# One transformer layer on one core: VectorE's step order in the projections, and the hand-over from attention to the experts

## The chip, the core and the metric

The kernel runs on one core of a Trainium2 chip. The metric is the device time of the program in microseconds. Three runs of the kernel before gave 1630.04, 1630.38 and 1631.72 us; the median is 1630.38 us.

The core has TensorE (PE), VectorE (DVE), ScalarE (ACT), GpSimd (POOL) and SyncE (SP). Each works through its own instructions in order and waits on semaphores. SP does no arithmetic here: it issues DMA transfers, and an issue that stands behind a waiting one waits too.

## The reference

The inputs are x (2 x 2048 x 512, float32) and the weights of one layer.

```
xn  = layernorm(x)
c   = layernorm_L(xh @ Wdkv.T) * g + b          # 16 heads, latent size 128
s   = (xh @ Wq @ Wuk.T) @ c.T / sqrt(128)       # causal mask, softmax
oh  = softmax(s) @ (c @ Wuv) @ Wo_h.T
attn = oh.reshape(...) @ Wo.T + bo
ffn = mean over the top 2 of 8 experts of relu(xn @ expert_w[e] + expert_b[e])
out = x + attn + ffn
```

## The kernel before, in words

The program runs in stages.

**Set-up**, to about 43 us: weights are loaded, folded and split into 16-bit high and low parts.

**Projections**, about 43 to 212 us. There are 32 tiles of 128 tokens. A chunk is four tiles; two batches take turns, so the loop body holds eight tiles (`PER_IT`), p = 0 to 7, and the fourth and last round is written out after the loop. `run_tiles` calls `step` on every engine. A step works on several tiles at once, at fixed distances ahead (`ahead_tile(i, p, o, more)` is the tile o places ahead): the keys and values of tile n, the queries of n+2 (`QUERIES_AHEAD`), the transposition of n+3, the normalised rows of n+4 (`ROWS_AHEAD`), and the statistics of x eight tiles ahead. VectorE's step before is: L963 normalises tile n+4 (`xn`); L971 and L976 make the variance of each head's latent; L978 the low half of the queries; L888 the statistics of x (in `means`; one tile, or the last two of a chunk followed by the aggregate L893); L989 the reciprocal `rs` that POOL needs for its product (L602); L995 the low half of the keys; and once per chunk the gate logits and their top 2 (L1003 to L1017). Once per chunk the step begins with L959, the reciprocal `rs4` of the root that ScalarE takes (L744, in `spread`) of the aggregated variances. ScalarE's step is: L759 the high half of `xn` (after L963), L765 the high half of the queries, L772 the transposed tile, L779 the root for L989, L785 the high half of the keys (before L995), L789 the values, L752. TensorE's matmuls on the transposed tile (L1221 and on) wait for L772.

**Attention**, about 212 to 1286 us: 32 heads. The last head's denominators and inverses go through DRAM by SP's queue; `scale` (L1103) on VectorE, `high_part` (L834) on ScalarE and `low_part` (L639) on POOL finish a head, and `keep` (L509) on SP stores it in `attnT`.

**Experts**, about 1286 to 1508 us: 72 tiles of 128 places (PT). POOL gathers the rows of a tile (`gather`, L661 and L664) into one of four buffers, TensorE turns them, ScalarE converts (`turned`, L865), TensorE multiplies (L1371) into one of two PSUM banks, VectorE does two operations (`rows`, L1133 and L1137) into `y_sb[u]`, u = 0 or 1, and SP stores it (`expert_rows`, L533; i counts pairs of tiles). L1133 waits until the store of the tile two before has landed. The end of the last head is put in between: `BESIDE` is the number of pairs that VectorE does before `scale` of the last head. SP issues five pairs of row stores, then `keep`, then three pairs, then waits for `o_out` and loads 1 MB of output weights (`comb_dram`), and then the first eight residual tiles (`residual`, L521), one after each further pair.

**Output**, from about 1508 us: TensorE projects (L1395) and VectorE adds attention, residual and the two gathered expert rows.

Of the kernel before, what the change touches and what calls it, by code (L numbers as in the profile page):

```python
# [6 lines left out]
def layer_kernel(nc, x, Wq, Wdkv, Wuk, Wuv, ln_g, ln_b, Wo_h, Wo, bo,  # L7
# [22 lines left out]
    CT = CH // P  # L30
# [12 lines left out]
    AHEAD_G = 4  # L43
# [16 lines left out]
    with ctx:  # L60
# [129 lines left out]
        OUT_RING = 8  # L190
# [41 lines left out]
        def count(n):  # L232

            return n + START
# [75 lines left out]
        NP_ = len(PIECES)  # L312


        FIRST_ROWS, BESIDE = 16, 3
        PV_LAG, ROW_LAG, BOUNCE_LAG, LOAD_FROM = 2, 1, 2, 1
        S1_FROM = 6

# [51 lines left out]
        def _(sp):  # L370
# [159 lines left out]
            def expert_rows(i):  # L530
                for u in range(2):
                    sp.wait_ge(s["y_done"], count(i * 2 + u + 1))
                    sp.dma_start(y_dram[ds((i * 2 + u) * P, P), :], y_sb[u]).then_inc(s[f"y_st{u}"], 16)  # L533

            for i in range(BESIDE + 2):
                expert_rows(i)
            keep(BH // HPB - 1, HPB - 1)
            for i in range(BESIDE + 2, BESIDE + 5):
                expert_rows(i)
            sp.wait_ge(s["o_out"], count(16 * BH))  # L540
            sp.dma_start(rest, comb_dram).then_inc(s["comb_in"], 16)
            for q in range(OUT_RING):
                expert_rows(BESIDE + 5 + q)
                residual(0, q)
            with sp.Fori(BESIDE + 5 + OUT_RING, PT // 2) as i:
                expert_rows(i)
            with sp.Fori(0, NT // OUT_RING - 1) as m:
                for q in range(OUT_RING):
# [9 lines left out]
        def _(pool):  # L558
# [98 lines left out]
            def gather(i, q):  # L657

                n = i * AHEAD_G + q
                pool.wait_ge(s["gt_ps"], count(n - AHEAD_G + 1))  # L660
                g.tensor_copy(cur_id[:, q:q + 1], ids[:, ds(n, 1)]).then_inc(s["cur_done"], 1)  # L661
                pool.wait_ge(s["cur_done"], count(n + 1))
                pool.sem_inc(s["step_at"], 1)
                g.indirect_dma_start(out=x_g[q], out_offset=None, in_=xn_dram,  # L664
                                     in_offset=bass.IndirectOffsetOnAxis(ap=cur_id[:, q:q + 1], axis=0)
                                     ).then_inc(s[f"xg_in{q}"], 16)
# [34 lines left out]
            for q in range(1, AHEAD_G):  # L701
                gather(0, q)
            add_halves(BH - 1, 1)
            for i in range(1, 3):
                for q in range(AHEAD_G):
                    gather(i, q)
            low_part(BH - 1)
            with pool.Fori(3, PT // AHEAD_G) as i:
                for q in range(AHEAD_G):
                    gather(i, q)  # L710

# [166 lines left out]
        def _(dve):  # L878
# [74 lines left out]
            def step(i, p, more):  # L953
# [19 lines left out]
                if at:  # L973
# [4 lines left out]
                    v.scalar_tensor_tensor(out=q_lo[:, :, tl * P:(tl + 1) * P], in0=PS[:, 1, :].rearrange("p (k c) -> p k c", k=KB),  # L978
                                           scalar=1.0 / WS, in1=q_hi[:, :, tl * P:(tl + 1) * P],
                                           op0=ALU.mult, op1=ALU.subtract).then_inc(s["ql_done"], 1)  # L980
                at = ahead_tile(i, p, ROWS_AHEAD + 4, more)
                if at and at[2] < CT - 1:
                    means(at[1], at[3], (at[2],) if at[2] < CT - 2 else (CT - 2, CT - 1))
                at = ahead_tile(i, p, QUERIES_AHEAD, more)
                if at:
                    n, u, tl, ii = at
                    dve.wait_ge(s["sd_done"], count(n + 1))
                    dve.wait_ge(s["xr_done"], count(n - 1))
                    v.reciprocal(rs[tl % 2][:], sd[tl % 2][:]).then_inc(s["rs_done"], 1)  # L989
                at = ahead_tile(i, p, 0, more)  # L990
                if at:
                    n, u, tl, ii = at
# [2 lines left out]
                    v.tensor_tensor(k_lo[:, :, c], PS[:, 5, :].rearrange("p (k c) -> p k c", k=KB), k_hi[:, :, c],  # L995
                                    ALU.subtract).then_inc(s["kl_done"], 1)
                at = ahead_tile(i, p, QUERIES_AHEAD, more)
                if at and at[2] == CT - 1:

                    lnk, cnt = linker(dve, s["dve_gates"], (ii * B + u) * 2)  # L1000
# [15 lines left out]
                    for k in range(TOP):  # L1016
                        v.tensor_tensor(chosen[:, k, ds(ii * CT + u * ST, CT), :],  # L1017
                                        iota[:, 0:NE].unsqueeze(1).to_broadcast([P, CT, NE]),
                                        idxf[:, :, k:k + 1].to_broadcast([P, CT, NE]), ALU.is_equal)
                    assert cnt[0] == 2  # L1020

            run_tiles(dve, step)

# [405 lines left out]
```

## Time and profile before

| | before |
|---|---|
| median of 3 runs | 1630.38 us |
| the profiled execution | 1630.04 us, span 1628.3 us |
| TensorE busy | 1516.4 us (93%) |
| VectorE busy | 1151.6 us (71%) |
| ScalarE busy | 900.6 us (55%) |
| GpSimd busy | 578.6 us (36%) |
| chain that ended last | PE 79%, DVE 10%, issue 5%, DMA 2%, ACT 2% |

The span is the time from the first to the last recorded instruction; the run's own time is 1.7 us longer. The busy times are means over stages with different limits. The chain that ended last is followed back from the last instruction, at each step to what released it. In a timeline a line is a start time, a length and an instruction as "output <- input", and in square brackets the idle time ahead of it with what ended that.

### The profile page before, as it was taken

The numbers are of one execution on the slowest core, as the hardware profiler recorded it, in microseconds if no ns is written. First come the engines' busy times: TensorE is split into PE (matmuls) and PEld (weight loads), VectorE is DVE, ScalarE is ACT, GpSimd is POOL, SyncE is SP. The second block draws the span as 40 slices with busy tenths as digits, with TensorE's granted clock in tenths as the row PEclk, the third lists the DMA queues.
The fourth block names the chain that finished last, engine by engine and source line by source line (L and its number), as shares of the span: only waits on it lengthen the run. The fifth ranks groups of instructions, "written<-read, shape, count | busy, mean of one in ns | idle before, by whom it ended". The sixth has DMA issues, their size and how long they took to land.

```text
span 1628.3 us, 44346 instructions
## 1 busy us (share of the span) xinstructions
PE 1516.4 (93%) x12544; PEld 809.4 (50%) x12545; DVE 1151.6 (71%) x2501; ACT 900.6 (55%) x1628; POOL 578.6 (36%) x780
## 2 busy tenths in 40 slices
PE   5799959999999999999999999999999999999688
PEld 2788824444444444444444444444444355555233
DVE  5799887777777777777778777777777244444267
ACT  1677726566666666666666666666666533333000
POOL 1444402445444432232223222322232443332653
PEclk8799969999999999999999999999999999999889
DMA  6488851322232223222322232223222367555787
GB/s 159 152 264 266 237 151 26 84 73 68 61 92 76 67 64 93 75 69 65 92 70 69 68 97 68 64 74 91 69 63 70 107 199 228 179 179 149 240 289 258
DMA packets 161453, 198.02 MB, mean 122 GB/s; under 512 B 45792, under 2 KB 95072, under 8 KB 161024
## 3 DMA queue, kind: packets, MB, share of 16 engines
q1 hardware_dynamic: 124224, 114.99, 24.0%
q10 hardware_dynamic: 24192, 46.72, 10.0%
q0 software_dynamic: 12992, 35.77, 7.4%
q8 instruction: 21, 0.34, 0.1%
q14 instruction: 24, 0.20, 0.0%
HBM read 109.13 MB, written 63.12 MB: 106 GB/s over the span
## 4 chain that ended last, share of the span: by engine, by line
PE 79%; DVE 10%; issue 5%; DMA 2%; ACT 2%; SPq 1%; POOL 1%; DVEq 0%; ACTq 0%; POOLq 0%
PE PS L1275 28%; PE PS L1330 28%; PE PS L1371 11%; PE PS L1395 6%; DVE pm L1082 5%; PE PS L1353 2%; DVE mx L1087 1%; PE PS L1221 1%; PE PS L1227 1%; ACT arena L772 1%; DVE arena L963 1%; PE PS L1256 1%; DVE mx L1086 1%; PE PS L1260 0%; PE PS L1192 0%
## 5 line engine op out<-in xcount | busy, mean ns | idle before, releaser
L1082 DVE TENSOR_REDUCE pm<-PS 128x1 f32<-128x512 f32 (+3 forms) x1280 | 715.7, 602 | 210.4 <-PE PS L1275 195.7
L846 ACT ACTIVATE arena<-PS 128x512 f32<-128x512 f32 (+1 forms) x1152 | 613.1, 574 | 285.3 <-PE PS L1275 263.2
L1275 PE MATMUL PS<-arena 97*64 97x512 f16 (+7 forms) x5120 | 695.4, 353 | 39.6 <-DVE pm L1082 20.9
L1330 PE MATMUL PS<-arena 128*33 128x512 f32 (+3 forms) x2560 | 635.3, 532 | 1.9 <-POOL arena L625 1.9
L1275 PEld LDWEIGHTS PS<-arena 96*64 96x64 f16 (+1 forms) x5120 | 328.6, 110 | 431.8 <-DVE pm L1082 143.9
L625 POOL TENSOR_SCALAR_AFFINE_SELECT arena<-arena 128x256 f32<-128x256 f32 (+1 forms) x256 | 110.6, 432 | 562.0 <-ACT arena L846 562.0
L1330 PEld LDWEIGHTS PS<-arena 128*33 128x33 f32 x2560 | 159.1, 111 | 82.1 <-POOL arena L625 3.0
L1371 PE MATMUL PS<-w_hi,arena 128*128 x576 | 171.3, 379 | 1.4 <-ACT arena L865 0.7
L865 ACT ACTIVATE arena<-PS 128x1024 f16<-128x1024 f32 x72 | 73.7, 1024 | 141.7 <-PE PS L1353 139.7
L1275 PE MATMUL PS<-later,deny 128*64 128x128 f16 x1024 | 145.3, 222 | 0.0
L1133 DVE SCALAR_TENSOR_TENSOR arena<-PS,eb_bc 128x512 f32<-128x512 f32 x72 | 49.8, 692 | 113.0 <-PE PS L1371 109.2
L1395 PE MATMUL PS<-comb_hl,arena 128*128 128x512 f16 x384 | 92.7, 398 | 23.7 <-issue 23.5
L855 ACT ACTIVATE arena<-PS 97x512 f32<-97x512 f32 x128 | 76.4, 597 | 60.9 <-PE PS L1330 43.1
L1371 PE MATMUL PS<-w_lo,arena 128*128 x288 | 109.2, 379 | 0.0
L1275 PEld LDWEIGHTS PS<-later,deny 128*64 128x64 f16 x1024 | 75.7, 112 | 57.7 <-issue 24.7
L719 POOL DMA_INDIRECT w_hi<-expert_rows,place x64 | 65.1, 1017 | 55.2 <-DMA expert_rows<-arena 20.1
L650 POOL TENSOR_TENSOR w_hi<-x_g,ws_col 128x512 f32 (+1 forms) x32 | 33.3, 1039 | 137.2 <-DVE bv_bc L1103 137.2
L1371 PEld LDWEIGHTS PS<-w_hi,arena 128*128 128x128 f16 x576 | 53.2, 98 | 53.2 <-issue 1.9
L1395 PEld LDWEIGHTS PS<-comb_hl,arena 128*128 (+1 forms) x384 | 38.6, 101 | 77.7 <-issue 38.1
L614 POOL DMA_INDIRECT token_of_place<-token_id,place_at x64 | 62.9, 982 | 16.5 <-issue 15.7
L664 POOL DMA_INDIRECT arena<-xn_rows,cur_id x54 | 52.6, 975 | 44.1 <-POOL cur_id L661 40.6
L596 POOL TENSOR_TENSOR arena<-arena 128x512 f16<-128x512 f32 x32 | 37.3, 1168 | 84.0 <-ACT arena L759 84.0
(172 smaller groups left out, 1305.4 us busy)
## 6 DMA issues: line engine op xcount, KB each, us to landing
expert_rows<-arena SPq DMA_DIRECT2D x72, 256.0 KB
comb_hl<-arena SPq DMA_DIRECT2D x256, 64.0 KB
arena<-q_pieces ACTq DMA_DIRECT2D x96, 128.0 KB
arena<-k_pieces ACTq DMA_DIRECT2D x96, 128.0 KB
v_rows<-arena SPq DMA_DIRECT2D x8, 1056.0 KB, 7.2
arena<-v_rows ACTq DMA_DIRECT2D x32, 264.0 KB
arena<-in_x SPq DMA_DIRECT2D x16, 512.0 KB, 5.8
xn_rows<-arena SPq DMA_DIRECT2D x16, 512.0 KB, 6.0
```

The costliest lines, as they stand in the source:

```text
L614: g.indirect_dma_start(out=id_dram, out_offset=bass.IndirectOffsetOnAxis(ap=place_at[:, k, i:i + 1], axis=0), in_=token_id[:, i:i + 1], in ...
L625: g.affine_select(out=both[:, :, 0:wm], in_=both[:, :, 0:wm], compare_op=ALU.is_ge, fill=nought, base=0, pattern=[[step, 2], [1, wm]], cha ...
L664: g.indirect_dma_start(out=x_g[q], out_offset=None, in_=xn_dram, in_offset=bass.IndirectOffsetOnAxis(ap=cur_id[:, q:q + 1], axis=0)).then_ ...
L719: g.indirect_dma_start(out=y_g[q][k], out_offset=None, in_=y_dram, in_offset=bass.IndirectOffsetOnAxis(ap=place[:, k, at:at + 1], axis=0)) ...
L846: a.activation(probs[kk % 4][:, a_ * CH:a_ * CH + w], PS[:, s2_bank(k, x), 0:w], ACT.Exp, scale=SCALE).then_inc(s["exp_done"], 1)
L855: a.activation(ot[q % 2][0:2 * HD + V1, :], PS[0:2 * HD + V1, 6 + q % 2, :], ACT.Copy).then_inc(s["ot_done"], 1)
L865: a.activation(xg_T[u].rearrange("p z k c -> p (z k c)"), PS[:, 4 + 2 * u:6 + 2 * u, :].rearrange("p z c -> p (z c)"), ACT.Copy).then_inc( ...
L1082: v.reduce_max(pm[:, c, r, p:p + 1], PS[:, S1_BANK[n], 0:w], AX).then_inc(s["s1_done"], 1)
L1275: last = t.matmul(PS[h:h + P // 2, bank, cols], lhsT[:, h:h + P // 2], rhs, start=start, stop=stop)
L1330: last = t.matmul(PS[rows_, 6 + c % 2, CH - wds[a]:CH], v_sb[pu % 2][:, j + a, :], probs[pk % 4][:, a * off:a * off + wds[a]], start=p_ in ...
L1371: last = t.matmul(PS[:, u, :], xg_T[u][:, z, k, :], w[:, ds(e, 1), k * E:(k + 1) * E].rearrange("p e c -> p (e c)"), start=q_ == 0, stop=q ...
L1395: last = t.matmul(PS[:, q, :], attnT[:, u * KB + k, ds(m, 1), z, at:at + P].rearrange("p o q -> p (o q)"), comb_hl[:, y, k, :], start=q_ = ...
```

## The change

Two places are changed. In VectorE's step of the projections L995 moves up behind L978, the reciprocal L989 comes behind it, and the statistics move to the end of the step and to seven tiles ahead instead of eight. At the start of the expert stage `BESIDE` is 2 instead of 3; SP issues three pairs of row stores, `keep`, the wait for `o_out`, the output weights and all eight residuals, and then the other rows in one loop; POOL does `low_part` after the gathers of tiles 4 to 7 instead of 4 to 11.

```diff
-        FIRST_ROWS, BESIDE = 16, 3
+        FIRST_ROWS, BESIDE = 16, 2
...
-            for i in range(BESIDE + 2):
+            for i in range(BESIDE + 1):
                 expert_rows(i)
             keep(BH // HPB - 1, HPB - 1)
-            for i in range(BESIDE + 2, BESIDE + 5):
-                expert_rows(i)
             sp.wait_ge(s["o_out"], count(16 * BH))
             sp.dma_start(rest, comb_dram).then_inc(s["comb_in"], 16)
             for q in range(OUT_RING):
-                expert_rows(BESIDE + 5 + q)
                 residual(0, q)
-            with sp.Fori(BESIDE + 5 + OUT_RING, PT // 2) as i:
+            with sp.Fori(BESIDE + 1, PT // 2) as i:
                 expert_rows(i)
...
             add_halves(BH - 1, 1)
-            for i in range(1, 3):
-                for q in range(AHEAD_G):
-                    gather(i, q)
+            for q in range(AHEAD_G):
+                gather(1, q)
             low_part(BH - 1)
-            with pool.Fori(3, PT // AHEAD_G) as i:
+            with pool.Fori(2, PT // AHEAD_G) as i:
...
-                at = ahead_tile(i, p, ROWS_AHEAD + 4, more)
-                if at and at[2] < CT - 1:
-                    means(at[1], at[3], (at[2],) if at[2] < CT - 2 else (CT - 2, CT - 1))
-                at = ahead_tile(i, p, QUERIES_AHEAD, more)
-                if at:
-                    n, u, tl, ii = at
-                    dve.wait_ge(s["sd_done"], count(n + 1))
-                    dve.wait_ge(s["xr_done"], count(n - 1))
-                    v.reciprocal(rs[tl % 2][:], sd[tl % 2][:]).then_inc(s["rs_done"], 1)
                 at = ahead_tile(i, p, 0, more)
                 if at:
...
                     v.tensor_tensor(k_lo[:, :, c], PS[:, 5, :].rearrange("p (k c) -> p k c", k=KB), k_hi[:, :, c],
                                     ALU.subtract).then_inc(s["kl_done"], 1)
                 at = ahead_tile(i, p, QUERIES_AHEAD, more)
+                if at:
+                    n, u, tl, ii = at
+                    dve.wait_ge(s["sd_done"], count(n + 1))
+                    dve.wait_ge(s["xr_done"], count(n - 1))
+                    v.reciprocal(rs[tl % 2][:], sd[tl % 2][:]).then_inc(s["rs_done"], 1)
                 if at and at[2] == CT - 1:
...
                     assert cnt[0] == 2
+                at = ahead_tile(i, p, ROWS_AHEAD + 3, more)
+                if at and at[2] < CT - 1:
+                    means(at[1], at[3], (at[2],) if at[2] < CT - 2 else (CT - 2, CT - 1))
```

VectorE in the loop of the projections, from the low half of the queries in the third step of a group of four (L978), before:

```order
L978 SCALAR_TENSOR_TENSOR arena<-PS,arena 128x4x128
L888 BN_STATS stats<-arena 128x6 x2
L893 BN_AGGR mv<-stats 128x2 x4
L989 RECIPROCAL rs<-sd 128x16
L995 TENSOR_TENSOR arena<-PS,arena 128x4x128
L963 TENSOR_SCALAR arena<-arena,mv,rs 128x512
L969 REGISTER_ALU
L971 TENSOR_TENSOR arena<-PS,arena 128x512
L976 TENSOR_REDUCE var<-arena 128x16
L978 SCALAR_TENSOR_TENSOR arena<-PS,arena 128x4x128
L989 RECIPROCAL rs<-sd 128x16
L995 TENSOR_TENSOR arena<-PS,arena 128x4x128
```

The same engine from the low half of the queries in the fourth step (L974 here), after (the line numbers are those of the changed kernel):

```order
L974 SCALAR_TENSOR_TENSOR arena<-PS,arena 128x4x128
L982 TENSOR_TENSOR arena<-PS,arena 128x4x128
L989 RECIPROCAL rs<-sd 128x16
L884 BN_STATS stats<-arena 128x6 x2
L889 BN_AGGR mv<-stats 128x2 x4
L954 ISA
L955 RECIPROCAL rs<-sd 128x4
L958 ISA
L959 TENSOR_SCALAR arena<-arena,mv,rs 128x512
```

L982 after is L995 before, L884 is L888, L889 is L893, L955 is L959 and L959 is L963. The statistics and the reciprocal stood ahead of the low half of the keys and now stand behind it; the aggregate stood a step and more ahead of the reciprocal `rs4` and now stands directly ahead of it.

SP's queue from the last head's inverses (L499) on, before:

```order
L499 DMA bv_bc<-inverses 128x1x512
L533 DMA expert_rows<-arena 128x512 x10
L509 DMA arena<-o_st 32x4x1024
L533 DMA expert_rows<-arena 128x512 x6
L541 DMA comb_hl<-output_pieces 128x4096
L533 DMA expert_rows<-arena 128x512 x2
L521 DMA arena<-in_x 128x512
```

and after:

```order
L499 DMA bv_bc<-inverses 128x1x512
L533 DMA expert_rows<-arena 128x512 x6
L509 DMA arena<-o_st 32x4x1024
L539 DMA comb_hl<-output_pieces 128x4096
L521 DMA arena<-in_x 128x512 x8
```

What was spread over the rows of tiles 10 to 31 now stands in one block between the rows of tile 5 and tile 6.

## Rows read from the trace of the kernel before

**Rows 1.** Whole-core windows: length, busy us of each engine (instructions), granted clock, DMA share, GB/s.
```profile
100.00:120.00 20.00, 18.49 (x252) 17.71 (x250) 18.35 (x51) 14.93 (x29) 8.82 (x8) 1.00 0.89 264
```

**Rows 2.** Waits, 60 to 200 us: engine and line, releaser, total us, times, longest.
```profile
ACT arena L759 <- DVE arena L963: 34.1, 28, 2.5
...
DVE arena L995 <- ACT arena L785: 3.6, 18, 0.2
```

**Rows 3.** Timeline, VectorE, 99 to 121 us: start, length, instruction, [idle before, releaser].
```profile
99.81 0.55 DVE L963 TENSOR_SCALAR arena<-arena,mv,rs 128x512 f32<-128x512 f32 x1
...
112.59 1.28 DVE L888 BATCH_NORM_STATS2 stats<-arena 128x6 f32<-128x512 f32 x2
...
113.94 0.38 DVE L893 BATCH_NORM_AGGREGATE mv<-stats 128x2 f32<-128x6 f32 x4
...
114.92 0.95 DVE L963 TENSOR_SCALAR arena<-arena,mv,rs 128x512 f32<-128x512 f32 x1
...
119.31 0.18 DVE L959 RECIPROCAL rs<-sd 128x4 f32<-128x4 f32 x1
...
119.63 0.55 DVE L963 TENSOR_SCALAR arena<-arena,mv,rs 128x512 f32<-128x512 f32 x1
```

**Rows 4.** Timeline, ScalarE, the same stretch.
```profile
118.98 0.30 ACT L744 ACTIVATE sd<-mv,eps 128x4 f32<-128x4 f32 x1
```

**Rows 5.** Timeline, VectorE, 179 to 190 us (last chunk).
```profile
179.38 0.55 DVE L963 TENSOR_SCALAR arena<-arena,mv,rs 128x512 f32<-128x512 f32 x1
...
182.71 0.69 DVE L995 TENSOR_TENSOR arena<-PS,arena 128x512 f16<-128x512 f32 x1 [0.23 <-ACT arena L785]
183.31 0.57 DVE L963 TENSOR_SCALAR arena<-arena,mv,rs 128x512 f32<-128x512 f32 x1
...
189.36 0.54 DVE L963 TENSOR_SCALAR arena<-arena,mv,rs 128x512 f32<-128x512 f32 x1
```

**Rows 6.** Timeline, VectorE, 58 to 59 us (start of the loop).
```profile
58.48 0.25 DVE L989 RECIPROCAL rs<-sd 128x16 f32<-128x16 f32 x1 [0.99 <-ACT sd L779]
58.69 0.18 DVE L959 RECIPROCAL rs<-sd 128x4 f32<-128x4 f32 x1
```

**Rows 7.** Timeline, TensorE, 112 us.
```profile
112.87 0.84 PE L1221 MATMUL PS<-arena 128*128 128x128 f16 x12 [1.17 <-ACT arena L772]
```

**Rows 8.** Timeline, TensorE, 1282 us.
```profile
1282.20 3.52 PE L1330 MATMUL PS<-arena 128*33 128x512 f32 x12 [1.85 <-POOL arena L625]
```

**Rows 9.** Windows, 1284 to 1286 us and 1343 to 1344 us.
```profile
1284.00:1286.00 2.00, 2.00 (x9) 0.35 (x5) 0.00 (x0) 0.22 (x1) 1.18 (x3) 0.50 0.38 102
...
1343.00:1344.00 1.00, 1.00 (x12) 0.73 (x11) 0.23 (x1) 0.00 (x0) 0.16 (x1) 1.00 1.05 393
```

**Rows 10.** Timeline, VectorE, expert stage, 1304 to 1317 us.
```profile
1304.29 0.69 DVE L1133 SCALAR_TENSOR_TENSOR arena<-PS,eb_bc 128x512 f32<-128x512 f32 x1 [1.85 <-PE PS L1371]
...
1308.06 0.69 DVE L1137 SCALAR_TENSOR_TENSOR arena<-arena,bo_bc 128x512 f32<-128x512 f32 x1
1308.66 0.75 DVE L1103 TENSOR_TENSOR bv_bc<-bv_bc,comb_hl 128x512 f32<-128x512 f32 x1
...
1316.54 0.69 DVE L1133 SCALAR_TENSOR_TENSOR arena<-PS,eb_bc 128x512 f32<-128x512 f32 x1 [1.72 <-PE PS L1371]
```

**Rows 11.** Timeline, SyncE's DMA queue, 1294 to 1346 us.
```profile
1294.61 0.60 SPq L499 DMA_DIRECT2D bv_bc<-inverses  x1
...
1321.37 0.64 SPq L509 DMA_DIRECT2D arena<-o_st  x1
...
1345.59 0.43 SPq L521 DMA_DIRECT2D arena<-in_x  x1
```

**Rows 12.** DMA issues: engine, kind, times, KB each, median us to landing.
```profile
k_pieces<-arena SPq DMA_DIRECT2D x32, 256.0 KB, 3.0
...
comb_hl<-output_pieces SPq DMA_DIRECT2D x1, 1024.0 KB, 5.6
```

**Rows 13.** The chain that ended last: start, length, what.
```profile
1319.78 2.59 PE PS L1371 x12
```

## The prediction

> **What bounds the kernel now.** I began with the page's slices and the chain of waits: the chain lies on TensorE for 79% of the span, so I looked for the stretches where that is not the whole story, and for what the diff touches in them. The diff touches two: the projection stage (VectorE's step per tile, 43 to 212 us) and the change from attention to experts (1280 us on). Next the windows: from 60 to 200 us TensorE and VectorE are both over nine tenths busy, ScalarE three quarters [rows 1]. The waits then say who leads. ScalarE waits in each of 28 steps for VectorE's normalised tile (L963), 34.1 us in all, and VectorE's low half of the keys (L995) waits in 18 steps for ScalarE's high half (L785), but 0.2 us at most [rows 2]. So one loop sets the pace: L963 on VectorE, five conversions on ScalarE, L995 on VectorE. What VectorE does meanwhile is hidden as long as it fits.
>
> How much fits is seen where the kernel before has no statistics to take, in the last chunk. There L963 starts at 179.38 and L995 at 182.71, after a wait for L785: 3.33 us, and the whole step takes 3.93 us; the next, with the gate work behind L995, takes 6.05 [rows 5]. With the statistics (L888) in the gap, four steps from 99.81 to 119.63 take 19.82 us [rows 3]. So the statistics now sit almost wholly under ScalarE's part of the loop.
>
> In the expert stage TensorE works without a gap on tiles of 3 us, 2.59 of them matmuls [rows 13]; VectorE waits for it before each [rows 10]. What can hurt there is a y_sb buffer that comes free too late: there are two, and the row store that frees one is issued by SyncE.
>
> **Part 1, VectorE's step.** No instruction is added or removed. L995 now stands directly behind the low half of the queries. The reciprocal L989, the statistics and their aggregate come after it, so out of the 3.33 us and onto the loop. Costs:
> - The reciprocal: 0.21 us from start to start (58.48 to 58.69) [rows 6]. I take 0.2 in each step.
> - Statistics: two in 1.28 us, and 1.35 us until the aggregate starts; the aggregate 0.38 [rows 3]. One costs 0.64.
> - The aggregate used to be finished a step and a half before its reciprocal (L959) needed ScalarE's square root. Now it is the last thing in front of it. The root takes 0.30 us [rows 4]; with two handoffs of 0.03 (root end 119.28 to L959 at 119.31) the round trip is 0.36, and L959 then takes 0.32 until L963 starts at 119.63 [rows 3].
> - L963 takes 0.55 us, or 0.95 when POOL's product (released by L989) runs beside it [rows 3]. Where L963 follows L989 at once it pays the full 0.4; behind one L888 I take half.
>
> Four steps then: 3.93 + 0.2 = 4.13; the gate step 6.05 + 0.4 + 0.2 + 0.64 = 7.29; 3.93 + 0.2 + 0.64 = 4.77; the fourth 3.93 + 0.2 + 0.2 + 1.35 + 0.38 + 0.36 + 0.32 = 6.74. The sum is 22.93 against 19.82: 3.1 us more. Six such groups have statistics, 18.7 us. The last eight steps have none; they pay the reciprocal and two slow L963, about 1.7. At the start the two statistics, aggregate and round trip fall behind the reciprocal that at 58.48 had waited for ScalarE, 1.35 + 0.38 + 0.36 = 2.1. Part 1: 22.5 us.
>
> Bounds. Below: a gain is possible only if ScalarE would run ahead of L963, which the 34.1 us of waiting contradict [rows 2]; the least is the moved statistics and reciprocals less what they already exposed, about 15 us. Above: no row shows an L888 beside POOL's product. Priced like L963, 0.4 for each of three per group, it adds 7 us. I take none of it: L963 is the one instruction in whose rows the slowing is seen. The Trainium skill (GPSIMD Engine Reference, the specifications at its head) says that VectorE and GpSimd contend only when the Vector instruction has two SBUF inputs or runs in a two-port mode; by that L888, with one input at single rate, pays nothing, and by the L963 row the sum would be those 7 us higher. The rows here show the slowing of L963 and cannot show that of L888.
>
> **TensorE's clock in part 1.** TensorE is busy 18.49 us in the 20 of about four tiles [rows 1], 4.6 per tile, so the long steps leave gaps: 7.29 - 4.6 = 2.7 us and 6.74 - 4.6 = 2.1 us, twelve in all. A gap of 1.17 us, the one per group now [rows 7], left the clock at 1.00 [rows 1]. A gap of 1.85 us at 1282 [rows 8] was followed by 0.50 from 1284 on [rows 9]. So the clock may well fall to 1.2 GHz behind some of the gaps. The window of 2 us there is low throughout, so a low stretch loses at least 1 us of matmul work; I estimate 1.7. Behind the gate step the next step is nearly long enough for it (4.77; I take 0.2 late); behind the fourth it is less so (4.13; 0.8 late). All twelve: 6 us; I take half, 3 us. Bounds 0 and 12 x 1.7 = 20 us.
>
> **Part 2, into the experts.** VectorE scales the last head after two pairs instead of three; it had run without a wait at 1308.66, and now stands in the wait of 1.85 us in front of 1304.29 [rows 10]. Its inputs are there: the load was issued at 1294.61 [rows 11], and 256 KB take about 3 us [rows 12]. ScalarE's and POOL's parts move likewise into idle time. They cost nothing; without that cover it would be some 3 us once.
>
> SyncE is another matter. The o_st store (`keep`) now follows the row of tile 5, whose second operation ends at 1308.06 + 0.69 = 1308.75 [rows 10]. The row store takes its turn, so `keep` is issued about 1309.3. Next SyncE waits for it to land, 3.0 us for 256 KB [rows 12]: 1312.3. Then come the 1 MB of comb_dram and all eight 256 KB residuals at once, nine issues of 0.45 (0.43 in [rows 11]), until 1316.4. Only then may SyncE issue the row of tile 6, which was ready at about 1312. Tile 8 needs that buffer. Its first operation stood at 1316.54 [rows 10] and may slip until 0.7 us before tile 10's matmuls at 1319.78 [rows 13], so to 1319.05. Ahead of the row in the queue are 3 MB. The first takes 5.6 us [rows 12], to 1317.9; the other two at 393 GB/s [rows 9] 5.3 us, to 1323.3; the row itself and the gathers of half a megabyte each that share the engines, some 2 us: 1325. TensorE stands still for 6 us, and by rows 8 and 9 comes back at the low clock, 1.5 more. Part 2: 7.5 us. Bounds: if the row does not queue behind the loads, 1316.4 + 3.0 = 1319.4, 0.4 us; with three gathers ahead as well, 10 us. I take the value near the queue's own sum.
>
> The Trainium skill (DMA: Bandwidth & Descriptors, "Queues, rings and completion order") says that on each DMA engine the descriptors of one issuing queue are taken in ring order, while different queues take turns. By that rule the row waits for all nine transfers; without it the term would be 0.4 us. The queue rows of this trace never have so much ahead of a row store, so none shows it.
>
> **Sum.** 22.5 + 3 + 7.5 = 33 us. The profiled execution took 1630.04 us, for a span of 1628.3, and the median is 1630.38; either gives about 1663 us.
>
> **Rivals.**
> - *The expert stage hides its part.* Row stores pass the loads; only part 1 and the clock count: 1630.4 + 25.5 = 1656. For it: the lower bound of 0.4. Against it: the count of bytes on one queue.
> - *The clock falls behind every gap, or L888 is slowed by POOL.* 1663 + 7 to + 17: 1670 to 1680. For it: the gap of 1.85 us. Against it: most of the loss falls into gaps that follow.
> - *The projection stage does not follow VectorE.* If the stage went by TensorE's 4.6 us per tile and DMA, only part 2 stays: 1638. Against it: TensorE has that gap in each group.
> - *Faster.* L995 earlier frees the key bank earlier, and with it TensorE and ScalarE; statistics a step later find their x already there. The price is VectorE's idle time, 1.65 us in 20 [rows 1], 10 us over the stage: 1620. It decides if ScalarE reaches L785 within 2.7 us of L963's start instead of 3.3. Against it: the last chunk shows 3.33 with nothing else in the way [rows 5].
> - *Nothing.* Moves within slack, 1630. It needs part 1 to be hidden by something I do not see.
>
> **Numbers.** Forecast as worked out 0.50, expert part hidden 0.17, clock or contention 0.16, part 2 alone 0.08, faster 0.05, nothing 0.04. The time is that of the forecast, 1663. The range 1644 to 1680 holds the first three cases, 0.83, with the bounds of part 1 (15 us below: 1645 without the rest) and of the clock; it leaves part 2 alone, nothing and faster out. A difference of 0.2% (3.3 us) is about what a measurement can tell; slower 0.91, within it 0.04, faster 0.05.
>
> **What would show it.** Part 1: L995 waits 0.6 to 0.8 us for L785 in nearly each step, where it waited at most 0.2; L959 waits about 0.3 us for the root; four steps take about 23 us. Wrong if they take 20. Clock: stretches of 0.50 between 60 and 200 us. Part 2: one wait of L1133 for the row store of tile 6, with TensorE idle 4 to 8 us some 40 us behind the last head's scores; wrong if no such wait is there. A stage that ends as before, at about 212 us, would make the prediction wrong as a whole.

## The result, and the profile after

The changed kernel takes 1657.95 us (median; 1655.73 to 1663.36 over four runs), the kernel before, on the same chip, 1630.21. The ratio is 1.0174, with a 95% interval of 1.0147 to 1.0200: slower by 27.7 us, between 24 and 32.6. The forecast was 1663 us, 33 us slower; the range held the time. How the two parts share those microseconds came out otherwise than worked out, as the stages show.

The span of each stage is worked out from the first or last start of an instruction in it (line numbers of before: L963, L995, L1082, L1133, L1395):

| stage, us | before | after | difference |
|---|---|---|---|
| start to the loop of the projections (fifth L963) | 59.0 | 59.5 | +0.5 |
| six groups of four steps with statistics | 120.4 | 136.6 | +16.2 |
| last eight steps, to the last L995 | 31.9 | 31.6 | -0.3 |
| to the first maximum of the scores | 16.8 | 16.9 | +0.1 |
| attention | 1036.2 | 1032.2 | -4.0 |
| last maximum to the last L1133 | 243.0 | 257.3 | +14.3 |
| output stage, to the end | 121.0 | 121.5 | +0.5 |

Attention is not touched by the change. In the profiles of the experiments below it takes between 1031.8 and 1036.2 us, whatever the kernel, so the -4.0 is the luck of this pair. Without it the stages differ by 31.3 us (27.3 for the whole span).

**The projections.** First the windows of the changed kernel, with the columns of [rows 1], to which they answer.

```profile
100.00:120.00 20.00, 16.39 (x198) 15.45 (x197) 14.55 (x45) 13.46 (x26) 7.36 (x7) 0.91 0.80 236
120.00:140.00 20.00, 17.80 (x236) 16.73 (x234) 16.14 (x48) 12.42 (x26) 7.80 (x7) 1.00 0.76 226
```

No engine is above nine tenths any more: VectorE has 14.55 and 16.14 us where it had 18.35. A stage in which everybody waits is bound by a chain of waits. The waits between 60 and 225 us name it (against [rows 2], which end at 200 us with a stage that ends at 212; L955 is L959 of before, L959 is L963, L982 is L995, L781 is ScalarE's L785, L740 the root):

```profile
ACT arena L755 <- DVE arena L959: 35.3, 27, 3.2
DVE arena L982 <- ACT arena L781: 26.5, 31, 1.0
...
PE PS L1216 <- ACT arena L768: 14.1, 13, 1.8
...
ACT sd L740 <- DVE mv L889: 12.0, 6, 2.0
PE PS L1251 <- ACT arena L748: 10.9, 8, 1.9
DVE rs L955 <- ACT sd L740: 2.2, 6, 0.4
```

The low half of the keys waited 3.6 us in all (7.2 up to 212 us), and waits 26.5 now, in 31 steps. ScalarE still waits for the normalised tile as before. The root is a new wait in both directions, six times. TensorE's gaps are not one per group but split over two lines, none above 1.9 us.

One group of four steps on VectorE, changed kernel (against [rows 3]):

```profile
120.05 0.69 DVE L982 TENSOR_TENSOR arena<-PS,arena 128x512 f16<-128x512 f32 x1 [0.86 <-ACT arena L781]
120.66 0.24 DVE L989 RECIPROCAL rs<-sd 128x16 f32<-128x16 f32 x1
120.82 0.64 DVE L884 BATCH_NORM_STATS2 stats<-arena 128x6 f32<-128x512 f32 x1
121.37 0.94 DVE L959 TENSOR_SCALAR arena<-arena,mv,rs 128x512 f32<-128x512 f32 x1
...
125.86 1.22 DVE L884 BATCH_NORM_STATS2 stats<-arena 128x6 f32<-128x512 f32 x2
...
127.89 0.18 DVE L955 RECIPROCAL rs<-sd 128x4 f32<-128x4 f32 x1 [0.36 <-ACT sd L740]
128.21 0.55 DVE L959 TENSOR_SCALAR arena<-arena,mv,rs 128x512 f32<-128x512 f32 x1
...
132.46 0.45 DVE L959 TENSOR_SCALAR arena<-arena,mv,rs 128x512 f32<-128x512 f32 x1
...
139.39 0.53 DVE L959 TENSOR_SCALAR arena<-arena,mv,rs 128x512 f32<-128x512 f32 x1
...
144.02 1.02 DVE L959 TENSOR_SCALAR arena<-arena,mv,rs 128x512 f32<-128x512 f32 x1
```

From 121.37 to 144.02 (the last line is the normalisation that begins the next group) four steps take 22.65 us: 6.84, 4.25, 6.93 and 4.63. L982 stands idle for 0.86 us, then everything that was moved follows behind it, and L959 last of all.

**The experts.** SyncE's queue in the timeline of the changed kernel (against [rows 11]):

```profile
1322.34 0.64 SPq L509 DMA_DIRECT2D arena<-o_st  x1
1328.42 0.33 SPq L539 DMA_DIRECT2D comb_hl<-output_pieces  x1
1328.79 4.17 SPq L521 DMA_DIRECT2D arena<-in_x  x8
1333.37 84.76 SPq L533 DMA_DIRECT2D expert_rows<-arena  x27
```

VectorE in the same timeline (L1128 is L1133 of before, the row of a tile):

```profile
1324.32 0.69 DVE L1132 SCALAR_TENSOR_TENSOR arena<-arena,bo_bc 128x512 f32<-128x512 f32 x1
1327.22 0.69 DVE L1128 SCALAR_TENSOR_TENSOR arena<-PS,eb_bc 128x512 f32<-128x512 f32 x1 [2.21 <-PE PS L1366]
...
1342.99 0.69 DVE L1128 SCALAR_TENSOR_TENSOR arena<-PS,eb_bc 128x512 f32<-128x512 f32 x1 [14.35 <-DMA expert_rows<-arena]
```

The row of tile 6 is ready at 1325.0 (1324.32 + 0.69). SyncE then sits in the wait for the o_st store until 1328.4 and in nine issues until 1333.4, and the row lands 9.6 us later, at 1343.0. TensorE's longest wait there, in the changed kernel's waits:

```profile
PE PS L1366 <- DVE arena L1128: 9.0, 1, 9.0
```

And two windows of the changed kernel, columns as in [rows 1]:

```profile
1338.00:1342.00 4.00, 0.00 (x0) 0.00 (x0) 0.00 (x0) 0.00 (x0) 0.00 (x0) 0.58 1.03 368
1342.00:1346.00 4.00, 2.04 (x5) 0.74 (x6) 2.64 (x4) 0.00 (x0) 0.00 (x0) 0.50 0.20 76
```

From 1338 to 1342 all engines but the DMA's stand still; those move 368 GB/s. When TensorE goes on, its clock is at 0.50.

### The profile page after: what moved, and what is told of

Its sections match the earlier page's. It is cut to its first block, busy times and chain, and to the rows that moved or that the text cites. A ratio compares the mean times of both kernels' runs of the same rounds, so it can differ in the third digit from the quotient of the medians.

```text
span 1655.6 us, 44474 instructions
## 1 busy us (share of the span) xinstructions
PE 1518.2 (92%) x12544; PEld 810.8 (49%) x12545; DVE 1149.1 (69%) x2501; ACT 902.6 (55%) x1628; POOL 579.7 (35%) x780
## 4 chain that ended last, share of the span: by engine, by line
PE 77%; DVE 10%; issue 6%; ACT 3%; DMA 2%; SPq 1%; DVEq 1%; POOL 0%; ACTq 0%; POOLq 0%
PE PS L1270 28%; PE PS L1325 27%; PE PS L1366 11%; PE PS L1390 5%; DVE pm L1077 4%; PE PS L1348 2%; ACT arena L761 1%; DVE arena L959 1%; ACT arena L781 1%; DVE mx L1082 1%; DVE stats L884 1%; PE PS L1251 1%; ACT arena L768 1%; DMA expert_rows<-arena 1%; PE PS L1216 1%
## 5 line engine op out<-in xcount | busy, mean ns | idle before, releaser
L1270 PEld LDWEIGHTS PS<-arena 97*64 97x64 f16 (+1 forms) x5120 | 329.8, 110 | 427.3 <-DVE pm L1077 136.1
L1128 DVE SCALAR_TENSOR_TENSOR arena<-PS,eb_bc 128x512 f32<-128x512 f32 x72 | 49.8, 692 | 128.5 <-PE PS L1366 112.2
L1366 PEld LDWEIGHTS PS<-w_hi,arena 128*128 128x128 f16 x576 | 53.9, 99 | 64.2 <-issue 14.3
L715 POOL DMA_INDIRECT w_hi<-expert_rows,place x64 | 64.1, 1002 | 57.1 <-DMA expert_rows<-arena 21.9
```

Of the source, the lines that this page charges most:

```text
L715: g.indirect_dma_start(out=y_g[q][k], out_offset=None, in_=y_dram, in_offset=bass.IndirectOffsetOnAxis(ap=place[:, k, at:at + 1], axis=0)) ...
L1270: last = t.matmul(PS[h:h + P // 2, bank, cols], lhsT[:, h:h + P // 2], rhs, start=start, stop=stop)
L1366: last = t.matmul(PS[:, u, :], xg_T[u][:, z, k, :], w[:, ds(e, 1), k * E:(k + 1) * E].rearrange("p e c -> p (e c)"), start=q_ == 0, stop=q ...
```

## The experiments

In all of them the kernel before runs beside; on those chips its median was 1624.7 to 1627.2 us, so I compare ratios. The range of its single runs (1621.4 to 1629.5) is as wide as the differences between the smaller cases.

### The step alone

The change of VectorE's `step` (the third and later hunks of the diff), with the hand-over as before.

> Only VectorE's step order in the projections is changed; the hand-over to the experts is that of before. Theory A (the moved statistics, reciprocals and the round trip for the root lie on the VectorE-ScalarE loop): four steps take 22.6 us instead of 20.0, L995 waits 0.86 us for L785 in each step, the last low half of the keys ends 16.4 us later, and the kernel takes 1630.2 + 16.4 = about 1646.6 us. Rival B (the long steps cost through TensorE's clock, which falls in the gaps): several stretches at 0.50 between 60 and 220 us, and a time that differs by several us from 1646.6 and spreads between runs. Rival C (most of the 27.7 us is the hand-over and the two parts do not add up): under 1640 us.

Measured 1643.84 us, ratio 1.0106 (1.0087 to 1.0126): 17 us slower. The stages in its profile: six groups 136.65 us, last eight steps 31.6, experts 243.8. Each group takes 22.5 to 22.8 us but one of 23.5, and that one has the only stretch at 0.50 between 60 and 220 us (3.4 us long). So theory A holds in its size, and the clock costs some 1.0 us, once; B and C fell. The changed kernel shows the same: one group of 23.5.

### The hand-over alone

The hunks on `BESIDE`, SyncE and POOL, with VectorE's step as before.

> Only the hand-over (BESIDE 2, SyncE's block of loads, POOL's gathers) is changed. Theory A: the two parts add up, so 1630.2 + 27.7 - 16.4 = about 1641.5 us; TensorE idle about 9 us once and at 0.50 for some 10 us after it, L1133 of tile 8 waiting 14 us for the row store. Rival C (the hand-over is the larger part): 1645 us or more. Rival D (the stall of the changed kernel was an accident of where the gathers fell in it): within 4 us of 1630.2.

Measured 1640.38 us, ratio 1.0096 (1.0070 to 1.0122): 15.6 us slower. TensorE's longest wait in the stage is 9.1 us, where the changed kernel has 9.0, so D fell. Behind it stands VectorE's, here in the waits of this kernel (14.35 us in the changed one):

```profile
DVE arena L1129 <- DMA expert_rows<-arena: 14.6, 1, 14.6
```

So the stall comes back in a kernel whose stage begins some 17 us earlier. The two parts, 17.3 and 15.6 us, make 33; the changed kernel's interval reaches 32.6, its median says 27.7. By stages they add: from the first L963 to the last L995 the step alone costs 17.8 us and the changed kernel 17.5; in the expert stage the hand-over alone costs 14.1 us and the changed kernel 14.3. So the hand-over is the smaller part, if not by much. Its loss is still 4 us more than theory A's 11.3, and no smaller than rival C's figure (1645 us, 15 over): the 11.3 was what was left of the 27.7, in which the attention stage's -4.0 is contained.

### Statistics alone, and the round trip

Two kernels: the statistics at the end of the step, the reciprocal left ahead of the low half of the keys; in the second with `ROWS_AHEAD + 4` instead of `+ 3`.

```diff
-                at = ahead_tile(i, p, ROWS_AHEAD + 4, more)
-                if at and at[2] < CT - 1:
-                    means(...)
                 at = ahead_tile(i, p, QUERIES_AHEAD, more)
                 if at:
...
                     assert cnt[0] == 2
+                at = ahead_tile(i, p, ROWS_AHEAD + 3, more)
+                if at and at[2] < CT - 1:
+                    means(...)
```

> Only the statistics move to the end of the step and to seven tiles ahead; the reciprocal stays ahead of the low half of the keys. Theory A: the reciprocal's 0.2 us per step are hidden again, four steps take 22.6 - 0.8 = 21.8 us, and the kernel 1630.2 + 6 x 1.8 + 2 for the start = about 1643 us. Rival E (what costs is the low half of the keys standing ahead, not the statistics): no change, 1630 us.

Measured 1638.15 us, ratio 1.0069 (1.0048 to 1.0090): 11 us slower, where theory A had 13. The groups take 21.8 to 21.9 us, as it had them, but one of 22.7 with the clock at 0.50. Rival E fell.

> As stats_end_seven (statistics at the end of the step, reciprocal ahead of the low half of the keys), but eight tiles ahead, so that the aggregate ends a step before the root is needed. Theory A (part of the step's cost is the round trip DVE-ACT-DVE for the root, with the aggregate directly ahead of L959): four steps take 0.4 us less than the 21.85 of stats_end_seven, 21.4 to 21.5, 2.5 us less over the kernel. Rival K (the round trip is hidden or costs more, through ScalarE's later steps, L752 behind the root): no difference, or 1 us per four steps.

Measured 1635.09 us, ratio 1.0052 (1.0035 to 1.0068). The groups of the profile are 21.3 to 21.5 us behind the first (21.9, as with seven), 0.4 to 0.6 less than with seven ahead. The intervals of the two times overlap, so the verdict rests on the rows. VectorE in the timeline of the kernel with seven tiles ahead:

```profile
103.56 0.38 DVE L893 BATCH_NORM_AGGREGATE mv<-stats 128x2 f32<-128x6 f32 x4
104.31 0.18 DVE L959 RECIPROCAL rs<-sd 128x4 f32<-128x4 f32 x1 [0.36 <-ACT sd L744]
104.64 0.55 DVE L963 TENSOR_SCALAR arena<-arena,mv,rs 128x512 f32<-128x512 f32 x1
```

The same with eight:

```profile
118.31 0.38 DVE L893 BATCH_NORM_AGGREGATE mv<-stats 128x2 f32<-128x6 f32 x4
118.60 0.51 DVE L963 TENSOR_SCALAR arena<-arena,mv,rs 128x512 f32<-128x512 f32 x1
...
122.58 0.18 DVE L959 RECIPROCAL rs<-sd 128x4 f32<-128x4 f32 x1
```

With eight ahead a whole step lies between aggregate and reciprocal, and L959 waits for nothing. The round trip costs 0.36 us, plus the 0.1 of the aggregate's tail.

### The reciprocal alone

Only L989 moves behind L995.

> Only the reciprocal moves behind the low half of the keys; the statistics stay where they were. Theory A: the statistics still fill ScalarE's part of the loop; the reciprocal costs 0.2 us in three of four steps (in the step with two statistics it changes nothing), 0.6 per four steps, and 0.2 in each of the last eight: 1630.2 + 3.6 + 1.6 = about 1635 us. Rival F (POOL's product, released later, slows L963 by 0.4 in each step where it follows at once): 1638 to 1642 us.

Measured 1626.91 us, ratio 1.0007 (0.9992 to 1.0021): no difference within 0.2%. The forecast of 1635, nearly 5 us over the kernel before, and F, which was higher still, both fell. The groups take 20.0 to 20.3 us, 121.1 in all for 120.4. VectorE in this kernel (here L989 is the low half of the keys, L996 the reciprocal):

```profile
103.41 0.24 DVE L996 RECIPROCAL rs<-sd 128x16 f32<-128x16 f32 x1
103.57 0.46 DVE L963 TENSOR_SCALAR arena<-arena,mv,rs 128x512 f32<-128x512 f32 x1
...
118.35 0.24 DVE L996 RECIPROCAL rs<-sd 128x16 f32<-128x16 f32 x1
118.77 1.23 DVE L963 TENSOR_SCALAR arena<-arena,mv,rs 128x512 f32<-128x512 f32 x1
```

POOL's product in the same kernel's timeline:

```profile
103.81 1.12 POOL L602 TENSOR_TENSOR arena<-arena,rs 128x512 f32<-128x512 f32 x1 [1.89 <-DVE rs L996]
...
118.67 1.05 POOL L602 TENSOR_TENSOR arena<-arena,rs 128x512 f32<-128x512 f32 x1 [1.68 <-DVE rs L996]
```

Where L963 follows the reciprocal at once it starts 0.24 us before POOL's product, takes 0.46 us, and POOL the longer time (1.12 for 1.05). Where something stands between and POOL is first, by 0.1 us, L963 takes 1.23. So the start decides: in this kernel's rows L963 takes 0.45 or 0.46 us wherever it is ahead by 0.16 us or more, and 1.23 us or more wherever POOL starts within 0.1 us of it on either side (at 179.38 L963 is ahead by 0.09 and takes 1.42).

That is also why the reciprocal is nearly free here. The four steps from 98.61 take 4.96, 6.19, 4.76 and 4.26 us, where before has 4.04, 6.36, 4.70 and 4.72 from 99.81: the slow L963 has moved into the first step and left the fourth. With the statistics behind L995 as well it is not free: the groups of the step alone are 0.7 to 0.9 us longer than those of the statistics alone. So the two moves cost 17.3 us together, and 11.2 and 1.1 each by itself.

### Statistics spread over the group

The other way round: what more fits under ScalarE? In the kernel before two statistics and the aggregate stand in the third step of a group and none in the fourth. Here each step takes one.

```diff
                 at = ahead_tile(i, p, ROWS_AHEAD + 4, more)
-                if at and at[2] < CT - 1:
-                    means(at[1], at[3], (at[2],) if at[2] < CT - 2 else (CT - 2, CT - 1))
+                if at:
+                    means(at[1], at[3], (at[2],))
```

> The kernel before, but with the statistics of a chunk's fourth tile taken in the fourth step of each group, where VectorE waits, instead of beside those of the third. Theory A (what fits in ScalarE's 3.3 us is free, what does not is paid): the third step loses one set of statistics and the aggregate that stuck out of it (0.8 us), the fourth takes them and sticks out by some 0.2 to 0.4; four steps take 19.4 instead of 20.0 us, the kernel 2.5 to 4 us less than before. Rival I (the loop is bound by VectorE's busy time, so moving work within it changes nothing): no change. Rival J (the root now comes late for L959): 2 to 3 us more.

Measured 1619.51 us against 1624.69, ratio 0.9964 (0.9951 to 0.9978): faster by 5.9 us, between 3.6 and 8. The 2.5 to 4 expected lie mostly below; the six groups alone gain 4.9. The groups take 19.1 to 19.2 us after the first two, where before had 19.8 to 20.0, and the six together 115.5 for 120.4. It beats both kernels. Its window answers [rows 1]:

```profile
100.00:120.00 20.00, 18.79 (x252) 18.12 (x251) 18.82 (x52) 15.85 (x31) 9.75 (x9) 1.00 0.91 275
```

The end of a group on VectorE in its timeline, with the fourth statistics in their place:

```profile
115.39 0.68 DVE L888 BATCH_NORM_STATS2 stats<-arena 128x6 f32<-128x512 f32 x1
116.15 0.44 DVE L893 BATCH_NORM_AGGREGATE mv<-stats 128x2 f32<-128x6 f32 x4
116.64 0.63 DVE L995 TENSOR_TENSOR arena<-PS,arena 128x512 f16<-128x512 f32 x1
117.18 0.17 DVE L959 RECIPROCAL rs<-sd 128x4 f32<-128x4 f32 x1
117.49 0.64 DVE L963 TENSOR_SCALAR arena<-arena,mv,rs 128x512 f32<-128x512 f32 x1
```

VectorE is at 18.8 us in 20. The L995 after the aggregate waits for nothing, and L959 finds its root ready: rivals I and J fell. Of the gain over the sum, 0.3 us per group may be L963, 0.64 to 0.72 here where it took 0.95 in [rows 3]; that is read from rows and not tried apart.

### The hand-over without SyncE's part

`BESIDE` 2 for VectorE and ScalarE and POOL's new order, SyncE's transfers at the tiles of before.

> The kernel before with BESIDE 2 on VectorE and ScalarE and POOL's new order, but SyncE's order as before (row stores, o_st store, output weights and residuals at the same tiles). Theory A (all of the hand-over's cost is SyncE's block): within 1.5 us of the kernel before. Rival H (POOL's wait for ScalarE in front of the gathers of tile 8 delays TensorE): 2 to 4 us more than before.

Measured 1624.34 us, ratio 0.9999 (0.9990 to 1.0008). No difference: the head's end moves into idle time, as the prediction had it, and all of the hand-over's cost is SyncE's.

### What in SyncE's part costs

Four kernels take the changed one and alter SyncE's block.

The residual loads one behind each pair of rows, the output weights at once:

```diff
             for q in range(OUT_RING):
+                expert_rows(BESIDE + 1 + q)
                 residual(0, q)
-            with sp.Fori(BESIDE + 1, PT // 2) as i:
+            with sp.Fori(BESIDE + 1 + OUT_RING, PT // 2) as i:
```

> The changed kernel, but the eight residual loads go one behind each further pair of row stores, as before; the output weights are still loaded at once behind the last o_st store. Theory A (the stall is the bytes ahead of the row of tile 6 in SyncE's queue): the 2 MB of residuals, 5 to 6 us at 390 GB/s, and their nine issues of 0.45 us are no longer ahead; TensorE's one stall falls from 9.0 to about 1 us, the 10 us at 0.50 behind it vanish, and the kernel takes 11 to 13 us less than the changed one: the one part that is left is the step, 17 to 19 us over the kernel before. Rival G (SyncE's wait for the o_st store, 6.1 us, and the order of the gathers hold the row back): a stall of 5 us or more is left, 25 us over the kernel before.

Measured 1650.75 us, ratio 1.0150 (1.0129 to 1.0171), 24 us over before; the interval overlaps the changed kernel's. The four runs fall apart, into 1646.1 and 1647.5 and 1654.0 and 1654.7, and the profile is that of the longest. In it the expert stage is 251.4 us for 257.3. SyncE's queue in the timeline of this kernel:

```profile
1330.72 1.00 SPq L533 DMA_DIRECT2D expert_rows<-arena  x2
```

VectorE's longest wait there, for the row of tile 6:

```profile
1340.29 0.69 DVE L1129 SCALAR_TENSOR_TENSOR arena<-PS,eb_bc 128x512 f32<-128x512 f32 x1 [9.38 <-DMA expert_rows<-arena]
```

TensorE behind it, in the timeline:

```profile
1341.23 1.03 PE L1367 MATMUL PS<-w_hi,arena 128*128 x2 [4.21 <-DVE arena L1129]
```

TensorE's stall is 4.2 us instead of 9.0: between theory A's 1 and G's 5. In these two profiles the residuals make 4.8 of it, and the wait for the o_st store with the output weights the rest. The row itself needs 9.6 us from its issue in both (1330.72 to 1340.29, and 1333.37 to 1342.99). What differs is the issue: 0.4 us behind that of the output weights here, 5.0 in the changed kernel, since SyncE is busy with the eight others. Whether 2 MB ahead in the queue would cost the same without that time, this pair does not tell, as both change at once.

Then the residual loads on ScalarE's queue, at the time of the output weights:

> The changed kernel, but the eight residual loads are issued by ScalarE behind its ninth expert tile's predecessor, after its own wait for the o_st store, at about the same moment and with the same bytes. Theory A1 (order within one queue): the row of tile 6 passes them and takes turns with them; the stall falls from 9.0 to 1 to 4 us, the kernel takes 5 to 10 us less than the changed one. Rival A2 (the total of bytes on the 16 engines, whichever queue): the stall stays at 7 us or more, and the time within 3 us of the changed kernel.

Measured 1653.30 us, ratio 1.0183 (1.0167 to 1.0198). Its time tells nothing of the queues: ScalarE itself had to wait for the o_st store and its eight issues, 13.1 us, and TensorE stood 9.2 us for ScalarE. The same again, with the loads behind the conversion of tile 9:

```diff
             high_part(BH - 1)
+            for n in range(2 * (BESIDE + 1), 2 * (BESIDE + 3)):
+                turned(n, n % 2)
+            act.wait_ge(s["o_out"], count(16 * BH))
+            for q in range(OUT_RING):
+                act.dma_start(xc[q], ...).then_inc(s[f"xc_in{q}"], 16)
-            with act.Fori(BESIDE + 1, PT // 2) as i:
+            with act.Fori(BESIDE + 3, PT // 2) as i:
```

> The changed kernel with the eight residual loads on ScalarE's queue, issued behind the conversion of tile 9, where the o_st store has landed, so ScalarE does not wait as it did for 13.1 us in residuals_act. SyncE issues the rows as they come, behind the output weights only. Theory A1 (order within one queue): the 2 MB do not hold up the rows of tiles 8 and 9; what is left is the 4 us stall of residuals_spread, 24 us over the kernel before. Rival A2 (bytes on the engines, whichever queue): tiles 10 and 11 wait for their row stores 3 us or more as well, 27 us or more over the kernel before.

Measured 1651.66 us, ratio 1.0151 (1.0134 to 1.0168). SyncE's queue in its timeline:

```profile
1328.75 0.33 SPq L539 DMA_DIRECT2D comb_hl<-output_pieces  x1
1329.46 39.76 SPq L533 DMA_DIRECT2D expert_rows<-arena  x13
```

ScalarE's queue beside it:

```profile
1328.75 4.28 ACTq L869 DMA_DIRECT2D arena<-in_x  x8
```

And VectorE's wait for the row of tile 6:

```profile
1337.55 0.69 DVE L1131 SCALAR_TENSOR_TENSOR arena<-PS,eb_bc 128x512 f32<-128x512 f32 x1 [8.73 <-DMA expert_rows<-arena]
```

What each queue moved from 1328 to 1338 us, in packets, MB and the share of the engines' time (q1 is SyncE's queue, q10 ScalarE's):

```profile
q1 hardware_dynamic: 396, 1.53, 43.6%
...
q10 hardware_dynamic: 394, 0.74, 20.2%
```

The same 3 MB start in the same microseconds, but 2 of them from another queue. The row of tile 6 lands 8.8 us after the issue of the output weights (1328.75 to 1337.55). In the changed kernel, with all of it in one queue, it was 14.6 (1328.42 to 1342.99). By 1338, when it had landed, ScalarE's queue had moved 0.74 of its 2 MB, and it goes on until about 1343. So the row did not wait for the residuals, as A1 has it. But only two of the eight had been issued ahead of it, where in the changed kernel all eight had. Of the 5.8 us saved, 4.2 are SyncE's own issues (the row is issued 0.7 us behind the output weights instead of 5.0); from its issue the row needs 8.1 us instead of 9.6. TensorE stands 3.3 us. For the row of tile 8 VectorE waits 3.3 us (to 1344.19), with residuals moving in the other queue beside it; but its idle time ahead of tile 10 is 3.3 us in the changed kernel too, where they have all landed, and 1.5 to 1.7 ahead of every tile without a stall. So this wait does not speak for A2 either. The time, 24.6 us over, is nearer to A1's 24 than to A2's 27, but its interval (21.8 to 27.4) holds both.

Last, the whole block kept together, but behind the rows of tiles 6 to 9:

```diff
             keep(BH // HPB - 1, HPB - 1)
+            for i in range(BESIDE + 1, BESIDE + 3):
+                expert_rows(i)
             sp.wait_ge(s["o_out"], count(16 * BH))
```

> The changed kernel, but SyncE stores the rows of tiles 6 to 9 before it waits for the o_st store and issues the block of 3 MB. Takes away the 6.1 us in which SyncE waits with a row ready, and keeps the block. Theory A (both parts count: wait 4 to 5 us, block 5 us of the 9.0): TensorE's stall is 4 to 6 us, for the row of tile 10, and the kernel takes 4 to 6 us less than the changed one. Rival L (the block alone makes the stall, the wait runs beside it): 8 us or more, the same time as the changed one. Rival M (the wait alone): no stall.

Measured 1653.46 us, ratio 1.0157 (1.0139 to 1.0175). SyncE's queue in its timeline:

```profile
1337.09 0.43 SPq L541 DMA_DIRECT2D comb_hl<-output_pieces  x1
1337.56 4.42 SPq L521 DMA_DIRECT2D arena<-in_x  x8
```

TensorE's longest wait in the stage, in the waits of this kernel:

```profile
PE PS L1368 <- DVE arena L1130: 4.1, 1, 4.1
```

The block alone stalls TensorE for 4.1 us. With the wait for the o_st store ahead of it, it was 9.0. So both parts count, about half each; L and M fell. The times alone do not show it: 1.0157 and the changed kernel's 1.0174 have overlapping intervals. The stage takes 251.3 us for 257.3: a stall half as long, and one stretch of 3.4 us at 0.50 behind it where the changed kernel has 10.2.

## Why the prediction was right, and where it was not

The direction and both main mechanisms were right. The order effect of L963 was wrong, several terms were mis-sized, and that the total came so near is in part luck: the errors of the two parts have opposite signs.

- *What bounds the stage.* Right. The loop L963, ScalarE, L995 holds the pace; the forecast wait of 0.6 to 0.8 us at L995 is 0.86 (0.91 in some steps).
- *Statistics, aggregate, round trip.* Right: the group takes 22.65 us for 22.93 forecast. The round trip shows as the 0.36 us worked out.
- *Six groups.* 18.7 forecast, 16.2 measured. I took 3.1 us per group from one group of before, 19.82; the six of before take 120.4, 20.06 each, as the first are longer. That base from one sample makes 1.5 of the 2.5 us. The rest is in the group: the six changed ones take 22.77 on average for 22.93, with the 1 us that the clock costs one of them contained; the gate step was put at 7.29 us and takes 6.8 to 6.9.
- *L963 beside POOL.* The failing step is "where L963 follows L989 at once it pays the full 0.4". It pays nothing there (0.45 us at 132.46) and is slow behind one L884 (0.94 at 121.37), where I took half. The four-step sum hid this; the last eight steps did not: 1.7 us forecast, -0.3 measured. In the last chunk the steps take 4.09, 6.05 and 4.08 us, where before has 3.93, 6.05 and 4.36: the reciprocal costs 0.2 in one of them, nothing in the gate step, and the third is shorter.
- *L888 beside POOL.* I took nothing, with 7 us as a bound. In the changed kernel L884 runs at 120.82 for 0.64 us, with POOL's product beside it from 120.98. There it began first, which spares L963 too. But of the two that run in 1.22 us from 125.86, the second starts at 126.41, 0.39 us behind POOL's product, and takes 0.67, where one alone takes 0.68 or 0.69. Neither is slowed. The trace of before had a row like it, beside another of POOL's operations: L888 at 44.98 takes 0.69 us, under an L596 that began at 44.76 and takes 1.31. What the Trainium skill states on what VectorE and GpSimd share (GPSIMD Engine Reference, the specifications at its head) agrees with these rows.
- *The start.* 2.1 us forecast. From the first L963 to the loop before takes 15.5 us, after 17.1: 1.6.
- *TensorE's clock.* 3 us forecast, 1.0 measured. The gaps were worked out as single ones of 2.7 and 2.1 us; in the trace they are split between two waits and none exceeds 1.9. In each of the six kernels with the whole changed step, and in that with the statistics seven ahead, the clock fell once between 60 and 210 us, for 3.4 us; in the other six it did not.
- *Part 1 in all*: 25.5 us forecast with the clock, 17.5 by stages (1.6 + 16.2 - 0.3) and 17.3 by the step alone.
- *Head's end hidden.* Right, by the run without SyncE's part.
- *SyncE's block.* The mechanism was right, place, buffer and tile included; the size was not: 7.5 us forecast, 14 measured. Four terms. The o_st store was taken to land in 3.0 us, as the key stores; it took until 1328.4, 6.1 us after its issue. That 3.0 was the lower of two prices for stores of this size, as the page of before has another:

```profile
q_pieces<-arena SPq DMA_DIRECT2D x32, 256.0 KB, 5.5
```

  Four gathers that POOL caught up on were issued beside the o_st store; that they made it late was not tried apart. They are of 256 KB each (128 rows of 2 KB), not of half a megabyte as the forecast has it. The nine issues took 5.0 us for 4.1. The row landed 9.6 us after its issue instead of 8.6. And the clock was priced at 1.5: it stays at 0.50 for 10.2 us in all, of which 5 us lie over matmuls, which costs about 2.5; the stage lost 5 us on top of the 9.0 of the stall, in which two gaps of 0.5 us around a late gather are contained.
- *The queue's order.* The Trainium skill's rule (DMA: Bandwidth & Descriptors, "Queues, rings and completion order") was given against the row store's passing. The packets agree: with the residuals on ScalarE's queue the row landed while most of them were still to come, and the two queues moved 396 and 394 packets side by side. That the order within one queue is what costs is not shown by itself: of the 5.8 us between 14.6 and 8.8 from the output weights to the landed row, 4.2 are SyncE's issues, and no run has all eight loads ahead of the row in another queue.
- *The total* came within 5.3 us. Part 1 was 8 us too high and part 2 6.5 too low, which leaves 1.5; nearly all of the rest is the attention stage, 4.0 us shorter in this pair of profiles, with which the change has nothing to do.

What stays open: how the 8 to 10 us that a row store needs behind 1 to 3 MB divide between the bytes ahead in the queue, the gathers and the write itself, and how much of the residuals' part is their bytes and how much SyncE's time to issue them. No run takes the gathers away.

## What to carry to other kernels

If an instruction waits on another engine, the room ahead of it is where the work without a deadline belongs; behind it the statistics here were paid in full. Fill that room evenly: one set of statistics per step instead of two in one made this kernel 0.36% faster. A DMA queue that also carries the stores which free a two-deep ring should have nothing large and no wait put ahead of them at once, even if those bytes are needed anyway.

## What had not been expected of the hardware

- VectorE's L963 and POOL's product beside it: where L963 begins 0.16 us or more ahead it is not slowed (0.46 us for 0.55 alone) and POOL's takes 1.11 to 1.20; where POOL's begins first, or within 0.1 us behind, it takes 1.05 and L963 is slowed (0.94 to 1.42, less where POOL's is half done).
- A 256 KB store took 6.1 us to land with gathers in a burst beside it, where the medians of two kinds of such stores elsewhere in the program are 3.0 [rows 12] and 5.5.
- Eight issues of 256 KB loads keep SyncE for 4.2 to 4.4 us, and a row store behind them waits that long for its own issue.
- Executions of the kernel before differ by up to 8 us on one chip (1621.4 to 1629.5) and by 10 between chips (to 1631.7). The attention stage, which no experiment touches, alone differs by 4.4 us between the profiles (1031.8 to 1036.2).
